# Negated maxima of two attention layers brought into the turned queries by one small turn and one DMA, with another merge order

### What does this kernel compute?

```python
def _L0_xattn_ref(query, key, value, mask, Wq, bq, Wk, bk, Wv, bv, Wo, bo):      # layer B, 16 heads of 16
    Q = proj(query, Wq, bq); K = proj(key, Wk, bk); V = proj(value, Wv, bv)
    scores = jnp.einsum('bhqd,bhkd->bhqk', Q, K) / math.sqrt(D_K)
    scores = jnp.where(mask == 0, jnp.float32(-1000000000.0), scores)
    attn = jax.nn.softmax(scores, axis=-1)
    context = jnp.einsum('bhqk,bhkd->bhqd', attn, V)
    ...
def _L1_xattn_ref(Q, K, V):                                                     # layer E, 16 heads of 16
    scores = jnp.einsum('bhqd,bhkd->bhqk', q, k) * scale
    attn = jax.nn.softmax(scores, axis=-1)
    out = jnp.einsum('bhqk,bhkd->bhqd', attn, v)
    ...
    x = _layernorm(x + _L0_xattn_ref(x, ctx, ctx, mask, ...), axis=-1)
    x = _layernorm(x + _L0_ffn_ref(x, ...), axis=-1)
    x = _layernorm(x + _L1_attn_ref(x, ...), axis=-1)
    x = _layernorm(x + _L1_xattn_ref(x, ctx, ctx), axis=-1)
```

### What does the change do?

`turn_again` no longer turns all 102 slots of every head. `shift` writes the three parts of the negated maxima of all 16 heads side by side into free space of the `rest` tile (48 columns per token block). Two TensorE transposes turn them into 48 rows in one bank, ScalarE copies the 48 rows by 256 tokens into `mT`, in the same free space, and one DMA on SyncE's queue writes `mT` into three rows of `qT` for all heads (3 partitions of 16 x 256 bfloat16). The first score waits for that DMA. VectorE has no copy of the second turn any more. BODY lists the segments of the layers in another order, while the order of the segments within each layer stays the same.

```diff
--- before.py
+++ after.py
@@ -100,16 +100,16 @@
 
 
 BODY = """
-e_in e_part1 c_in e_part2 d_in c_gate e_turnq e_turnk d_proj c_comb e_max0 c_up0a e_max1 c_up0b e_max2 e_max3 c_down0a
-e_shift e_again d_conv e_score0 e_score1 e_weigh0 e_score2 d_silu e_weigh1 c_down0b e_score3 e_weigh2 e_weigh3 d_token
-e_out c_up1a c_up1b a_norm c_down1a e_res a_proj e_apply f_in a_rope c_down1b f_up0 a_part1 d_norm f_up1 a_part2
-c_up2a c_up2b d_chan c_down2a a_turnq f_round0 a_turnk d_gram c_down2b d_blocks c_up3a c_up3b c_down3a f_round1
-d_grams d_fir0 d_place d_fir1 f_down f_res f_apply a_score0 c_down3b a_score1 d_fir2 c_up4a a_weigh0 a_score2 d_fir3
-a_weigh1 a_score3 a_weigh2 a_weigh3 c_up4b a_out b_in c_down4a b_ctx d_one4 d_fir4 a_res d_two4 a_apply c_down4b
-c_up5a d_twb4 d_one5 b_x c_up5b d_fir5 d_two5 b_proj d_twb5 b_part1 c_down5a d_one6 d_fir6 d_two6 d_sums b_part2
-c_down5b d_scan0 b_turnq c_up6a d_scan1 c_up6b d_scan2 b_turnk c_down6a d_scan3 b_max0 c_down6b d_turn b_max1 d_gate
-d_gated b_max2 c_up7a b_max3 b_shift c_up7b d_logit c_down7a b_again d_weight c_down7b b_score0 d_mix b_score1
-b_weigh0 b_score2 b_weigh1 b_score3 b_weigh2 b_weigh3 d_ms d_out b_out c_res d_res c_apply d_apply b_res b_apply
+e_in e_part1 d_in c_in e_part2 c_gate d_proj e_turnq e_turnk c_comb e_max0 c_up0a e_max1 c_up0b e_max2 e_max3 c_down0a
+e_shift d_conv e_again c_down0b e_score0 e_score1 e_weigh0 e_score2 e_weigh1 e_score3 d_silu e_weigh2 e_weigh3 c_up1a
+e_out c_up1b c_down1a a_norm e_res d_token c_down1b c_up2a c_up2b a_proj e_apply f_in a_rope d_norm c_down2a f_up0
+a_part1 f_up1 a_part2 c_down2b a_turnq c_up3a c_up3b d_chan c_down3a f_round0 d_gram d_blocks a_turnk c_down3b c_up4a
+c_up4b c_down4a f_round1 d_grams d_fir0 f_down d_place d_fir1 f_res d_fir2 f_apply a_score0 c_down4b a_score1 a_weigh0
+a_score2 a_weigh1 a_score3 a_weigh2 a_weigh3 c_up5a d_fir3 a_out b_in d_one4 d_fir4 b_ctx a_res d_two4 c_up5b a_apply
+d_twb4 b_x d_one5 d_fir5 b_proj d_two5 b_part1 c_down5a c_down5b d_twb5 b_part2 c_up6a d_one6 d_fir6 c_up6b b_turnq
+b_turnk d_two6 c_down6a d_sums d_scan0 c_down6b d_scan1 b_max0 d_scan2 b_max1 d_scan3 b_max2 d_turn d_gate b_max3
+b_shift d_gated c_up7a b_again c_up7b d_logit c_down7a d_weight b_score0 d_mix b_score1 b_weigh0 b_score2 b_weigh1
+b_score3 b_weigh2 d_ms b_weigh3 d_out b_out d_res c_down7b c_res d_apply c_apply b_res b_apply
 """.split()
 assert [n for n in BODY if n[0] in "efab"] == ONE
 assert [n for n in BODY if n[0] == "d"] == TWO and [n for n in BODY if n[0] == "c"] == THREE
@@ -186,14 +186,11 @@
     def at(segment, *uses):
         u.extend((segment, use, bank) for use, bank in uses)
 
-    def turned(l, segment, use):
-        at(f"{l}_{segment}", *((f"{l}_{use}{i}", i) for i in range(4)))
-
     def attention(l, again):
         if again:
             for g in range(4):
                 at(f"{l}_max{g}", *((f"{l}_m{h}", h % 4) for h in range(4 * g, 4 * g + 4)))
-            turned(l, "again", "rT")
+            at(f"{l}_again", (f"{l}_rT", 0))
         for g in range(5):
             if g < 4:
                 at(f"{l}_score{g}", *((f"{l}_s{h}", h % 2) for h in range(4 * g, 4 * g + 4)))
@@ -342,6 +339,9 @@
                 s.os = (xTf, hf)
                 s.on = s.rest[:, :, 0:H, :].rearrange("p t h d -> p t (h d)")
                 s.rc = sb(f"rc_{g}", [P, T, H])
+                free = [s.rest[:, t, H:2 * H, :].rearrange("p h d -> p (h d)").bitcast(BF16) for t in range(T)]
+                s.mT = free[0][0:3 * H, 0:S]
+                s.m3 = free[1][:, 0:T * 3 * H].rearrange("p (t i h) -> p t i h", t=T, i=3)
 
         at_ = Attn("f")
         oTf = xTf
@@ -420,6 +420,8 @@
         for l in "abe":
             att[l] = {n: signal(f"{l}_{n}", 1) for n in
                       ("p1", "r1", "p2", "p3", "copies") + (("src",) if l != "e" else ("v",)) + (("shift",) if l != "a" else ())}
+            if l != "a":
+                att[l]["max_in"] = signal(f"{l}_max_in", 1, 16)
             att[l]["turned0"] = signal(f"{l}_turned0", 4, 16)
             att[l]["turned1"] = signal(f"{l}_turned1", 4, 16)
         c_diff = signal("c_diff", 1)
@@ -538,6 +540,11 @@
                 yield f"{l}_turnk"
                 turn_heads(b, l, last, 1)
 
+            def max_rows(b, l):
+
+                sp.wait_ge(*PS.taken(f"{l}_rT", b))
+                sp.dma_start(at_.qT[MAX0:MAX0 + 3, :, :], at_.mT).then_inc(*att[l]["max_in"].up)
+
             def layer_a(b):
                 yield "a_norm"
                 sp.wait_ge(*xo["x2_ready"](b, 0))
@@ -548,6 +555,8 @@
 
             def layer_b(b):
                 yield from turns(b, "b", ("a_s15", b))
+                yield "b_again"
+                max_rows(b, "b")
 
             def layer_d(b):
                 yield "d_blocks"
@@ -575,6 +584,8 @@
                 sp.wait_ge(*xo["x6_ready"](b, 0))
                 sp.dma_start(ctxb[:, :, :], at(d["ctx"], b)).then_inc(*ctxb_in.up)
                 yield from turns(b, "e", ("b_s15", b + LAG["e"] - 1))
+                yield "e_again"
+                max_rows(b, "e")
 
             def layer_f(b):
                 yield "f_apply"
@@ -734,15 +745,6 @@
                     mm = product(o[:, m], [(w[:, c, m * P:(m + 1) * P], xT[:, c, :]) for c in range(C)])
                 mm.then_inc(*PS.full(use))
 
-            def split_turn(b, l, a, n, use, which, i):
-
-                o = PS[f"{use}{i}"].bitcast(BF16).rearrange("p (h s) -> p h s", h=4)
-                pe.wait_ge(*PS.free(f"{use}{i}", b))
-                for j in range(4):
-                    for t in range(T):
-                        mm = pe.transpose(o[0:n, j, t * P:(t + 1) * P], a.split[:, t, which, 4 * i + j, 0:n], identb[:, :])
-                mm.then_inc(*PS.full(f"{use}{i}"))
-
             def maxima(b, l, a, g):
                 if g % 2 == 0:
                     pe.wait_ge(*att[l][f"turned{g // 2}"](b))
@@ -755,9 +757,13 @@
                     mm.then_inc(*PS.full(use))
 
             def turn_again(b, l, a):
+                use = f"{l}_rT"
+                o = PS[use].bitcast(BF16)
                 pe.wait_ge(*att[l]["shift"](b))
-                for i in range(4):
-                    split_turn(b, l, a, SLOT, f"{l}_rT", 0, i)
+                pe.wait_ge(*PS.free(use, b))
+                for t in range(T):
+                    mm = pe.transpose(o[0:3 * H, t * P:(t + 1) * P], a.m3[:, t, :, :].rearrange("p i h -> p (i h)"), identb[:, :])
+                mm.then_inc(*PS.full(use))
 
             def score(b, l, a, h, rows_):
                 use = f"{l}_s{h}"
@@ -888,8 +894,7 @@
                 for g in range(4):
                     yield f"b_score{g}"
                     if g == 0:
-                        for i in range(4):
-                            pe.wait_ge(*PS.taken(f"b_rT{i}", b))
+                        pe.wait_ge(*att["b"]["max_in"](b))
                     yield from heads(b, "b", a, g, SLOT, False)
                 yield from heads_out(b, "b", a, False)
                 yield "b_res"
@@ -1117,8 +1122,7 @@
                 for g in range(4):
                     yield f"e_score{g}"
                     if g == 0:
-                        for i in range(4):
-                            pe.wait_ge(*PS.taken(f"e_rT{i}", b))
+                        pe.wait_ge(*att["e"]["max_in"](b))
                     yield from heads(b, "e", a, g, SLOT, False)
                 yield from heads_out(b, "e", a, False)
 
@@ -1205,12 +1209,11 @@
                     elif part == 2:
                         ins.then_inc(*att[l]["copies"].up)
 
-            def turned(b, a, use, dst, n):
-
-                for i in (0, 2):
-                    act.wait_ge(*PS.filled(f"{use}{i}", b))
-                    act.copy(dst[0:n, 4 * i:4 * i + 4, :], PS[f"{use}{i}"].bitcast(BF16).rearrange("p (h s) -> p h s", h=4)[0:n])\
-                        .then_inc(*PS.drained(f"{use}{i}"))
+            def max_turned(b, l):
+
+                use = f"{l}_rT"
+                act.wait_ge(*PS.filled(use, b))
+                act.copy(at_.mT, PS[use].bitcast(BF16)[0:3 * H, 0:S]).then_inc(*PS.drained(use))
 
             def weights(b, l, a, g, func, bias):
 
@@ -1256,7 +1259,7 @@
                 act.wait_ge(*att["b"]["r1"](b))
                 part_copies(b, "b", a, qs, ks, 2)
                 yield "b_again"
-                turned(b, a, "b_rT", a.qT, SLOT)
+                max_turned(b, "b")
                 for g in range(4):
                     yield f"b_score{g}"
                     yield from weights(b, "b", a, g, ACT.Exp, 0.0)
@@ -1385,7 +1388,7 @@
                 qs, ks = (a.rest[:, :, H * i:H * i + H, :].rearrange("p t h d -> p t (h d)") for i in range(2))
                 part_copies(b, "e", a, qs, ks, 2)
                 yield "e_again"
-                turned(b, a, "e_rT", a.qT, SLOT)
+                max_turned(b, "e")
                 for g in range(4):
                     yield f"e_score{g}"
                     yield from weights(b, "e", a, g, ACT.Exp, 0.0)
```

(13 more changed lines are left out.)

### What did one profiled run look like?

How to read it: one execution, slowest core, us unless ns; L and a number is a source line. 1 busy time by engine, 2 the same in 40 slices (tenths; PEclk the granted TensorE clock), 3 DMA queues, 4 the chain that set the end, 5 groups by cost and what they waited for, 6 DMA issues and landing times.

```text
span 3851.2 us, 52451 instructions
## 1 busy us (share of the span) xinstructions
PE 3140.6 (82%) x19460; PEld 2356.0 (61%) x19460; DVE 2442.1 (63%) x5735; ACT 1448.4 (38%) x2874; POOL 353.0 (9%) x710
## 2 busy tenths in 40 slices
PE   1577888989898988889898988989898988977554
PEld 0355666757575766757575766757575766756342
DVE  5224656676766757677666757676766766675743
ACT  1323343444434343443434343443434343432211
POOL 1000101010010101010010101010010101010100
PEclk9688989999999999999899989999999999998666
DMA  2232343332342333432332333422342333322010
GB/s 74 47 90 72 86 85 78 83 75 64 83 91 61 78 85 78 93 76 53 88 85 61 82 81 78 95 63 64 81 93 61 78 86 78 79 60 53 15 24 3
DMA packets 591192, 275.33 MB, mean 71 GB/s; under 512 B 464712, under 2 KB 553440, under 8 KB 590944
## 3 DMA queue, kind: packets, MB, share of 16 engines
q1 hardware_dynamic: 488544, 137.75, 19.0%
q10 hardware_dynamic: 102400, 134.23, 11.4%
HBM read 156.55 MB, written 14.68 MB: 44 GB/s over the span
## 4 chain that ended last, share of the span: by engine, by line
PE 56%; DVE 19%; ACT 11%; issue 6%; DMA 3%; SPq 3%; POOL 2%; PEldq 0%; DVEq 0%; PEld 0%; POOLq 0%; ACTq 0%
PE bank L709 20%; PE bank L930 7%; ACT pt_f L1191 5%; PE bank L786 5%; PE bank L766 3%; DVE nm_f L1574 2%; PE bank L753 2%; SPq L531 2%; DMA kT_f<-split_f 2%; PE bank L1091 2%; ACT split_f L1202 2%; PE bank L1012 2%; PE bank L718 2%; PE bank L1032 1%; PE bank L1023 1%
## 5 line engine op out<-in xcount | busy, mean ns | idle before, releaser
L930 PE MATMUL bank<-c_w,c_hb 128*128 128x256 f32 x2048 | 511.8, 392 | 6.6 <-PEq L1164 4.5
L709 PE MATMUL bank<-xTc,c_w 128*128 128x256 f32 x2048 | 501.1, 393 | 9.4 <-DVE yc L1718 6.6
L1191 ACT ACTIVATE pt_f<-bank 128x512 f32<-128x512 f32 x768 | 416.7, 595 | 238.7 <-PE bank L766 237.1
L1574 DVE TENSOR_REDUCE nm_f<-bank 128x2 f32<-128x512 f32 x512 | 315.4, 682 | 244.0 <-PE bank L753 240.9
L709 PEld LDWEIGHTS bank<-xTc,c_w 128*128 128x128 f32 x2048 | 390.2, 197 | 73.0 <-issue 10.8
L930 PEld LDWEIGHTS bank<-c_w,c_hb 128*128 128x128 f32 x2048 | 379.5, 195 | 71.9 <-issue 14.2
L1293 ACT ACTIVATE c_hb<-bank,cols 128x256 f32<-128x256 f32 x512 | 214.3, 470 | 554.9 <-PE bank L709 554.9
L1794 DVE SCALAR_TENSOR_TENSOR region<-vpad,cols,region 128x256 f32<-128x256 f32 x1024 | 414.5, 478 | 0.0
L766 PE MATMUL bank<-qT_f,kT_f 102*128 102x256 bf16 (+1 forms) x1536 | 285.7, 291 | 146.9 <-ACT pt_f L1191 97.1
L766 PEld LDWEIGHTS bank<-qT_f,kT_f 102*128 102x128 bf16 (+1 forms) x1536 | 109.3, 99 | 329.9 <-ACT pt_f L1191 229.0
L1191 ACT ACTIVATE xTf<-bank 128x512 f32<-128x512 f32 x112 | 66.8, 596 | 403.6 <-PE bank L718 375.3
(11 more groups left out here) (307 smaller groups left out, 5193.7 us busy)
## 6 DMA issues: line engine op xcount, KB each, us to landing
c_w<-in_c_w ACTq DMA_DIRECT2D x256, 512.0 KB, 4.7
gram_scratch<-region SPq DMA_DIRECT2D x32, 256.0 KB, 6.3
x<-in_x SPq DMA_DIRECT2D x16, 256.0 KB, 3.0
x<-in_ctx SPq DMA_DIRECT2D x16, 256.0 KB, 3.1
ctxb<-in_ctx SPq DMA_DIRECT2D x16, 256.0 KB, 3.0
out_dram<-x SPq DMA_DIRECT2D x16, 256.0 KB, 2.2
qT_f<-split_f SPq DMA_TRANSPOSE x192, 3.4
kT_f<-split_f SPq DMA_TRANSPOSE x192, 3.4
```

What stands on the lines that cost most here:

```text
L709: mm = pe.matmul(out_ap, l, r, start=(i == 0), stop=(i == len(pairs) - 1))
L930: mm = pe.matmul(PS[use][:, t * D:(t + 1) * D], c_hb[:, k, t * P:(t + 1) * P], c_w2[:, e % W_SLOTS, k, :], start=(k == 0), stop=(k == HC - 1))
L1191: act.activation(dst, PS[use].rearrange("p (c s) -> p c s", c=c), func, **kw).then_inc(*PS.drained(use))
L1574: dve.tensor_reduce(a.nm[:, :, h], PS[use].rearrange("p (t s) -> p t s", t=T), AX.X, ALU.max, negate=True)\
```

### What were the times without the change?

| What | Before |
| --- | --- |
| Time, median of 3 runs | 3857.47 us (3849.73 to 3866.94) |
| Profiled execution: its own time | 3852.97 us |
| Profiled execution: span | 3851.2 us |
| TensorE matmuls, busy | 3140.6 us (82%) |
| VectorE, busy | 2442.1 us (63%) |
| ScalarE, busy | 1448.4 us (38%) |
| GpSimd, busy | 353.0 us (9%) |
| Chain of waits, by engine | PE 56%, DVE 19%, ACT 11%, issue 6%, DMA 3%, SPq 3% |
| Granted TensorE clock, mean | 0.918 of full speed |

### What was predicted before the run?

The prediction took TensorE to set the pace where the change acts. From 3857 us it took 33 for the turn (58 less 25 idle) and 24 for moved products and fewer copies, giving near 3800 us, range 3740 to 3855.

### Did it help?

Run time went down by 2.6%.

| | Before | After |
| --- | --- | --- |
| Median | 3857.11 us (4 runs, 3849.73 to 3866.94) | 3755.34 us (4 runs, 3753.88 to 3766.73) |
| Ratio, with its 95% interval | | 0.9741 (0.9712 to 0.9770) |
| Span of the profiled execution | 3851.2 us | 3753.0 us |
| TensorE busy | 3140.6 us | 3101.0 us |
| TensorE idle (span less busy) | 710.6 us | 652.0 us |

The kernel is 101.8 us faster, 2.6%; the prediction said 57 us. In the profiled execution 98.2 us went: 39.6 of TensorE's busy time and 58.6 of its idle time.

A forecast was written before the change was run, and what follows sets the result against it.

The forecast's parts named there:

- TensorE sets the pace, and work taken from it is worth nearly its full length: Per batch period of 215.6 us TensorE is busy 189.3; work removed saves nearly its length unless its replacement leaves a wait.
- The path from the maxima to the scores does not get shorter: Layer E, first transpose to first score: 2.97 us before, about 3.5 after, from 0.35 transposes, 0.4 copy and 2.7 DMA.
- Layer E keeps 1.6 us of idle time per batch, layer B none, 25 us in all: Gaps between turn and scores: expert products fill layer B's; layer E's keeps some 1.6 us idle, 25 us in all.
- The way to the slower side: DMA lands after 8 us or more, score stages wait for ScalarE: about 3885 us; slower by over 0.5% given 0.10.
- The turn gives 33 us: Second turn in layers B and E: 58 us less TensorE work over 16 batches, less 25 us idle, gives 33 us.
- the transposes' 58: Second turn in layers B and E: TensorE's work falls 3.6 us per batch, 58 us over 16 batches.
- Products moved out of the score stages into layer F's rounding, and the shorter copies, give 24 us: Two fewer ScalarE copies before the first exponentials, and products moved into layer F's VectorE rounding: 1.5 us per batch, 24 us.

### Why was the prediction right in direction and too small?

The change took the kernel from 3857.11 to 3755.34 us, 101.8 us; the forecast was 3800 us, 57 faster.

**Main cause.** The gain has two halves. With the old turn of 32 transposes, the new merge order and only layer D's convolution kept behind the turn's copies, the kernel took 3806.93 us: the order is worth 49 us, and it comes out of TensorE's idle time (710.6 to 652.0 us, with 10.2 us more busy time). The small turn in that order, with the convolution ahead of it, is worth the other 52 us, and it comes out of TensorE's busy time (3150.8 to 3101.0 us, with the idle time unchanged). But the small turn with the old order took 3874.02 us, 15 more than before, and the new order exactly as written with the old turn 3885.02 us, 26 more.

**TensorE sets the pace, and work taken from it is worth nearly its full length.** Right, where nothing is left waiting. With 30 of the 32 transposes put back into the kernel after it took 3839.45 us, 84 more, for about 60 us of transposes; the rest went with 92 us more at the half clock.

**The path from the maxima to the scores does not get shorter.** Right: 3.18 us in layer E from the first transpose to the first score where 2.97 stood (forecast 3.5), with a copy of 0.37 us (forecast 0.4) and a DMA of 2.42 us (forecast 2.7). The two small transposes take 0.29 us, not 0.15. The page "DMA: Bandwidth & Descriptors" of the Trainium skill gives a fixed cost of about 2.0 us for a DMA, mostly the wait for the last write to be confirmed, in its section on the anatomy of one DMA on GpSimd's path (this one went through SyncE's queue); this transfer of 24 KB agrees roughly, with 2.42 us.

**Layer E keeps 1.6 us of idle time per batch, layer B none, 25 us in all.** The sum is right within a few us, but by luck, as the term per batch was too large. TensorE waits for the DMA 17 times, 22.5 us in all: 0.97 us in a batch in the middle of the run, and up to 3.0 us in the few turns where the pipeline fills and drains. The forecast took only the expert product off the path of 3.5 us, though the transposes run in it too, and the path itself was 0.3 us shorter. Layer B's first score does not wait for the DMA in the middle of the run. Without the DMA the kernel took 3740.49 us, 15 less: little of that is idle time (2.8 us less in the profiles), the rest busy time (9.1 us less), and the scores in layer E then ran at a granted clock of 1.00, which is 2.4 GHz. The way to the slower side, a DMA that lands after 8 us, did not occur.

**The turn gives 33 us.** It gave 52 in the new order, together with the early convolution. The sum took 25 us of new waiting for the DMA off the transposes' 58. The waiting came (22.5 us, where the copies of the old turn cost 3.0 in that order), but TensorE's idle time as a whole was the same with the small turn as with the old one (652.0 us both), so nothing was to be taken off.

**Products moved out of the score stages into layer F's rounding, and the shorter copies, give 24 us.** This term was mis-sized, by half: the order gave 49 us. The old turn with all its copies stood in the kernel that showed this, so shorter copies have no part in the 49. The place was right in part: the waits for VectorE's rounding fell by 27.0 us and the score stages wait no longer for ScalarE than before (92.8 us, 97.1 before). The forecast had not looked at the others. The wait for the old turn's copy in front of the scores fell from 16.8 to 3.0 us, as an expert product stands there now. The one for layer D's turned input fell by 15.6 us, of which 10.3 came back as a wait for layer C's.

**What the prediction did not have: the terms do not add.** It took turn and order as two sums. The runs showed two couplings and a cost in the clock.

- The order as written needs the small turn. All engines follow one list of segments. The new list puts the convolution, 18 VectorE operations that take 7.16 us together, ahead of the segment that held VectorE's two copies; with the copies still there TensorE waits 76.8 us for them where 16.8 stood. With the convolution kept behind them 78 us came back.
- The turn needs the order. With one expert product (1.99 us) taken out of the gap between turn and scores in layer E the kernel after took 3803.41 us, 48 more: no better than the old turn in the new order. The same product put into that gap in the old order gained 6 us, within the noise: the waits for the DMA fell by 27.0 us, but the score stages it left waited 17.0 us more for ScalarE, and the time at the half clock did not fall (738 us where 744 stood).
- An open gap cost more than its length. With the small turn in the old order TensorE was busy 0.17 us of 3 us in front of layer E's scores, and the next 7 us ran at a granted clock of 0.50, which is 1.2 GHz. Over the 13 batches in the middle of the run that clock was 0.52 on average; with the 32 transposes in the gap it was 0.77, from 0.56 to 1.00. Over the run the time at the half clock rose from 630 to 744 us, 48 of these 114 us within 32 us behind layer E's turn in the 13 batches. The busy time fell by only 15.7 us although about 60 us of transposes were gone, so by this estimate some 44 us came back as slower matmuls. The page "TensorE: Matmul & The Clock Gate" of the Trainium skill puts the penalty, under its terms, at the time spent at the low clock times the share of pulses held back. By that rule the 114 us would cost 57 us, an estimate from the page's formula, and the 44 us estimated from the trace agree roughly.

**What stays open.** The time at the half clock did not follow the idle time in every run (92 us more of it, with 1.8 us less idle time, when the transposes were put back). Nor did it always follow the gap in layer E: with that gap filled in the old order, the clock behind it rose from 0.52 to 0.96, and the time at the half clock over the run stayed. So what it will be for an order not yet run can't be said from these traces. And the kernel after with the convolution kept behind the turn wasn't tried, so the 52 us of turn and early convolution are not split.

### What carries over to other kernels?

Here, replacing engine work by a DMA of 2.4 us paid only with independent work of about that length in the gap, and only where the stage that gave this work up could spare it; check which stage that is. Where several engines follow one merged order, a removed instruction on a side engine is also a freed place in that order: look for what could not be moved ahead of it before. Test such coupled edits apart and together, since here an edit that made the kernel 15 us slower and one that made it 26 us slower made it 102 us faster together.

### What did the runs show that was not expected?

In the batch period shown with the small turn in the old order, 2.9 us of waiting in front of the scores were followed by 7 us at the half clock, and over the run the lower clock took back an estimated 44 of about 60 us of saved work. Without the DMA and its wait, the scores of layer E ran at the full clock in all 13 batches in the middle of the run; with it, and 0.97 us of waiting in front of them, at 0.57 to 0.80 of it, averaged over the 7 us behind the first score. The DMA from 48 partitions into 3, 512 bytes a row, 24 KB, took 2.46 us from its issue to the next matmul (2022.80 to 2025.26, timeline of the kernel after), with two loads of 256 KB issued on the same queue right behind it. The blocks of 16 KB of layer D's inverse land in 1.8 us.
